# Cross-attention and expert FFN on 8 cores: row maxima subtracted by matmuls onto the turned scores, score units in pairs, both weight parts made by GpSimd

## The edit

The subtraction in SBUF is gone from all three engines. After a quad's four maxima VectorE splits them into a high and a low part (`split_max`), TensorE turns these into rows (`turn_max`), ScalarE copies the rows to SBUF (`keep_max`), and `less_max` adds their negative to the four banks with the turned, unshifted scores by eight matmuls of 32 rows and 256 columns. The exponentials wait for that. There are four banks for turned scores instead of two, three for scores, and the later stages use banks of these. Scores are issued for two units at once (the first three together), in alternating strips. `weigh(3)` is one call, not two. GpSimd makes both parts of the weights. `find_rows` makes the constants once.

```diff
+            def high_weights(p):                     # now on GpSimd
+                cols = gate_up_of(p)
+                pool.wait_ge(gate_up_loaded[p >= SECOND_LOAD], 16)
+                nc.gpsimd.tensor_copy(gate_up_high[:, cols], gate_up_t[:, cols]).then_inc(weights_high, 1)
...
-            shift(0)
...
-            low_weights(4)
+            for p in range(PARTS):
+                high_weights(p)
+                low_weights(p)
             rsqrt2(0)
...
+                for n in range(2):
+                    for u in units:
+                        groups, r = heads_of(u)
+                        t, rows = tile_of(u), slice(r * ROWS, (r + 1) * ROWS)
+                        last = nc.tensor.matmul(score_banks[u % 3][:, n * S:(n + 1) * S], q_pack[rows, groups[n], t * P:(t + 1) * P],
+                                                k_pack[rows, groups[n], :], start=True, stop=True)
...
             def turn(u):
-                for engine in HEADS_ON[SHIFT_ON[u]]:
-                    pe.wait_ge(shifted[engine], shifted_before(engine, u))
+                pe.wait_ge(maxed, maxed_before(u))
...
-                    pe.wait_ge(exps_done, u - 1)
+                    pe.wait_ge(exps_done, u - PER_QUAD + 1)
...
+            def turn_max(q):
+                pe.wait_ge(max_split, q + 1)
...
+                nc.tensor.transpose(ps_o[:, 0:P], max_parts[:, q, :].bitcast(f32), ident[:]).then_inc(max_turned, 1)
+
+            def less_max(q):
+                pe.wait_ge(max_rows_ready, q + 1)
...
+                for n in range(2):
+                    for r in range(PER_QUAD):
+                        rows = slice(r * ROWS, (r + 1) * ROWS)
+                        last = nc.tensor.matmul(ps_e[r][:].rearrange("p (k n s) -> p k n s", k=TT, n=2)[:, :, n, :], less_row[rows, n, :],
+                                                max_rows[rows, q, :].unsqueeze(1).to_broadcast([ROWS, TT, P]), start=False, stop=(n == 1))
+                        if n == 1:
+                            last.then_inc(scored, 1)
...
             # TensorE's list
+            scores(0, 1, 2)
             lay_keys(1)
             lay_queries(1)
+            turn(0)
             scores(3)
...
+            turn(3)
+            turn_max(0)
+            scores(6, 7)
+            less_max(0)
+            turn(4)
+            scores(8, 9)
...
+            scores(14, 15)
+            turn(11)
+            less_max(2)
+            weigh(1)
             turn_o(0)
+            turn(12)
+            turn_max(3)
+            turn(13)
             turn_o(1)
+            turn(14)
             turn_back(0)
+            turn(15)
+            less_max(3)
             project_o(0)
+            weigh(2)
             turn_x(0)
             turn_o(2)
-            weigh(3, range(EARLY))
-            weigh(3, range(EARLY, PER_QUAD))
+            weigh(3)
             route(0)
...
+            def keep_max(q):
+                act.wait_ge(max_turned, q + 1)
+                nc.scalar.copy(max_rows[:, q, :], ps_o[:, 0:P]).then_inc(max_rows_ready, 1)
 
             def exps(u):
+                act.wait_ge(scored, u + 1)
+                nc.scalar.activation(prob[:, u].rearrange("p k n s -> p (k n s)"), ps_e[u % PER_QUAD][:], ACT.Exp).then_inc(exps_done, 1)
...
             # ScalarE's list, its end
+            keep_max(3)
+            exps(12)
             keep_o_t(0)
+            exps(13)
             keep_o(2)
             exps(14)
+            exps(15)
             keep_x2(0)
...
+            def split_max(q):
+                quad = mx[:, PER_QUAD * q:PER_QUAD * (q + 1), :]
+                parts = max_parts[:, q].rearrange("p (r c) -> p r c", c=ROWS)
+                high, low = parts[:, :, 0:4:2], parts[:, :, 1:4:2]
...
+                nc.vector.tensor_copy(high, quad).then_inc(max_high, 1)
+                dve.wait_ge(max_high, q + 1)
+                nc.vector.tensor_tensor(low, quad, high.bitcast(f32), ALU.subtract).then_inc(max_split, 1)
...
             # VectorE's list
+            find_rows()
             maxima(0)
...
+            split_max(2)
             maxima(12)
             maxima(13)
+            maxima(14)
+            maxima(15)
+            split_max(3)
+            over_sums(0)
             over_sums(1)
             residual(0)
```

More of the change, by code:

```diff
@@ L45 @@
 QUADS = UNITS // PER_QUAD
[L47 to L51, removed]
 ROUTED_PART = 2 * P
@@ L68, in heads_of @@
     return range(u % PAIRS // PER_QUAD * 2, u % PAIRS // PER_QUAD * 2 + 2), u % PER_QUAD
[L71 to L77, removed]
 def maxed_before(u, n=1):
@@ L158, in build @@
         v_ext = sb("v_ext", [P, TT, H, ROWS])
-        sco = sb("sco", [P, UNITS, 2, S])
+        masked = sb("masked", [P, UNITS, 2, S])
         mx = sb("mx", [P, UNITS, 2])
-        prob = sb("prob", [P, UNITS, 2, TT, P])
+        prob = sb("prob", [P, UNITS, TT, 2, P])
+        max_parts, max_rows = sb("max_parts", [P, QUADS, P], f32r), sb("max_rows", [P, QUADS, P], f32r)
+        row_of, less_row = sb("row_of", [P, 2]), sb("less_row", [P, 2, P], f32r)
         o_raw = sb("o_raw", [P, QUADS, 2, P])
@@ L192, in pb @@
             return es.enter_context(nc.psum_tensor(name, [P, 512], f32))
[L194 to L208, removed]
+        score_banks = [pb(f"ps_s{n}") for n in range(3)]
+        ps_e = [pb(f"ps_e{r}") for r in range(PER_QUAD)]
+        ps_o = pb("ps_o")
+        ps_chain = score_banks[1:3]
+        ps_xn, ps_q = [ps_o[:, 0:P], score_banks[1][:, 0:P]], [score_banks[0][:, 0:P], score_banks[1][:, 0:P]]
+        ps_k, ps_v = ps_e[2][:, 0:S], ps_o[:, 0:TT * D]
+        ps_keys = ps_e[0:2]
+        ps_queries = [ps_e[3][:, 0:2 * P], ps_e[2][:, 0:2 * P], ps_e[3][:]]
+        gate_up_banks = [score_banks[0], *ps_e[0:3]]
+        turn_banks = [ps_e[3], ps_o]
         ps_down = [(bank[:, 0:D], bank[:, D:2 * D]) for bank in ps_chain]
@@ L224, in build @@
         scores_done, maxed = sem("scores_done"), sem("maxed")
-        shifted = {"P": sem("shifted_pool"), "A": sem("shifted_act"), "D": sem("shifted_dve")}
-        turned, exps_done = sem("turned"), sem("exps_done")
+        parts_zeroed, rows_found, less_row_ready = sem("parts_zeroed"), sem("rows_found"), sem("less_row_ready")
+        max_high, max_split, max_turned, max_rows_ready = sem("max_high"), sem("max_split"), sem("max_turned"), sem("max_rows_ready")
+        scored, exps_done = sem("scored"), sem("exps_done")
         weighted, o_kept, o_turned = sem("weighted"), sem("o_kept"), sem("o_turned")
@@ L292, in _ @@
             nc.gpsimd.tensor_tensor(rstd1[:], var1[:], neg_half[:], ALU.pow).then_inc(rstd1_ready, 1)
[L294 to L299, removed]
             def rsqrt2(t):
@@ L305, in rsqrt2 @@
                     .then_inc(rstd2_ready, 1)
+            nc.gpsimd.memset(max_parts[:].bitcast(f32), 0.0).then_inc(parts_zeroed, 1)
             pool.wait_ge(mid_loaded, 16)
@@ L325, in weigh_hidden @@
                     .then_inc(hid_weighted[i], 1)
-            shift(0)
[L329 to L341, removed]
+            for p in range(PARTS):
+                high_weights(p)
+                low_weights(p)
             rsqrt2(0)
-            low_weights(3)
-            low_weights(4)
             rsqrt2(1)
@@ L382, in lay_queries @@
                 if n == 2:
-                    pe.wait_ge(queries_ready[1], 1)
+                    pe.wait_ge(queries_ready[0], 1)
                 for m, g in enumerate(groups):
@@ L412, in project_v, with scores @@
                 last.then_inc(v_done, 1)
[L414 to L420, removed]
+            def scores(*units):
+                for u in units:
+                    if u >= 3:
+                        pe.wait_ge(maxed, maxed_before(u - 3))
+                    if u < PAIRS and u % PER_QUAD == 0:
+                        pe.wait_ge(keys_ready[u // PER_QUAD], 1)
+                        pe.wait_ge(queries_ready[u // PER_QUAD], 1)
@@ L421, in scores @@
                     if u == PAIRS:
                         pe.wait_ge(queries_ready[2], 1)
[L423 to L428, removed]
@@ L430, in turn @@
-            def turn(u):
-                for engine in HEADS_ON[SHIFT_ON[u]]:
-                    pe.wait_ge(shifted[engine], shifted_before(engine, u))
-                if u < 2:
-                    pe.wait_ge(keys_ready[u], 1)
-                else:
-                    pe.wait_ge(exps_done, u - 1)
+                for n in range(2):
+                    for u in units:
+                        groups, r = heads_of(u)
[3 more added lines that the diff above has]
+                        if n == 1:
+                            last.then_inc(scores_done, 1)
@@ new lines, in turn @@
+            def turn(u):
+                pe.wait_ge(maxed, maxed_before(u))
+                if u == 0:
+                    pe.wait_ge(keys_ready[0], 1)
+                elif u == 1:
+                    pe.wait_ge(keys_ready[1], 1)
+                elif u == 2:
+                    pe.wait_ge(queries_ready[1], 1)
```

(193 more changed lines are left out.)

4 lines of the change are left out of this document (removed).

## The program it belongs to

```python
# one core: x [256,128], ctx [256,128], mask [256,256], 16 heads of 8, everything float32
q, k, v = heads(layernorm(x) @ w_q.T + b_q), heads(ctx @ w_k.T + b_k), heads(ctx @ w_v.T + b_v)
scores = q @ k.T / sqrt(8) + mask                 # [16 heads, 256 queries, 256 keys]
x = x + merge(softmax(scores) @ v) @ w_o.T + b_o
z = layernorm(x)
w = route(sigmoid(z @ router.T), e_bias)          # 2 of 4 groups, then 4 of 16 experts, scaled by 2.5
shared = (silu(z @ sg.T) * (z @ su.T)) @ sd.T     # width 128
routed = sum_e w[:, e] * ((silu(z @ gate[e].T) * (z @ up[e].T)) @ down[e].T)   # width 64 each
return x + shared + routed
```

## Baseline

| | |
|---|---|
| time of three executions | 52.87, 56.76 and 56.78 us (median 56.76) |
| span of the profiled execution | 51.4 us on the slowest core, 51.0 to 51.4 on the eight |
| granted TensorE clock | 1.00 on core 2, the slowest |
| attention units, first scores to last `weigh` | 10.0 to 33.2 us of the span |

### Profiler output for the unedited kernel

The page is one execution under the profiler, slowest core; times in us unless marked ns, Lnnn a source line. Parts: engine busy times, 40 slices in busy tenths (PEclk is TensorE's granted clock), DMA queues, the critical chain, the costliest instruction groups (busy, mean ns, idle before and its releaser), DMA issues.

```text
span 51.4 us, 1163 instructions; the slowest of 8 cores (51.0 to 51.4 us)
## 1 busy us (share of the span) xinstructions
PE 46.0 (89%) x385; PEld 35.0 (68%) x385; DVE 37.9 (74%) x178; ACT 28.6 (56%) x68; POOL 23.8 (46%) x38
## 2 busy tenths in 40 slices
PE   3999789999999999999999769999979999989900
PEld 1334548786876778777779468895848889968900
DVE  1898644379997999999899936166999698987020
ACT  4700266236966974993889729069548649064200
POOL 4980550009934580799995589700046200280000
DMA  0593999981000000000000000000000000001001
GB/s 0 140 222 90 323 335 289 319 305 79 0 6 0 0 13 0 0 0 0 0 0 13 0 0 0 0 0 6 0 0 0 13 0 0 0 0 41 16 0 51
DMA packets 1158, 2.91 MB, mean 57 GB/s; under 512 B 128, under 2 KB 512, under 8 KB 1152
## 3 DMA queue, kind: packets, MB, share of 16 engines
q1 hardware_dynamic: 1152, 2.84, 19.6%
HBM read 2.70 MB, written 0.13 MB: 55 GB/s over the span
## 4 chain that ended last, share of the span: by engine, by line
PE 59%; DVE 16%; DMA 9%; ACT 7%; issue 4%; SPq 1%; DVEq 0%
PE ps_t L442 13%; DMA front_sb<-front 9%; PE ps_o L459 7%; PE ps_s L426 7%; PE ps_chain L553 7%; DVE sco L887 3%; DVE sco L880 3%; ACT L734 2%; PE ps_o L538 2%; PE ps_w L362 2%; PE ps_chain L390 2%; PE ps_w L538 2%; PE ps_chain L387 2%; PE ps_w L426 2%; ACT g_act L734 2%
## 5 line engine op out<-in xcount | busy, mean ns | idle before, releaser
L298 POOL TENSOR_TENSOR sco<-sco,mx 128x512 f32<-128x512 f32 (+1 forms) x11 | 10.2, 934 | 7.5 <-DVE mx L880 7.4
L703 ACT ACTIVATE prob<-ps_t 128x512 f32<-128x512 f32 (+1 forms) x18 | 9.5, 549 | 3.2 <-PE ps_t L442 3.0
L442 PE MATMUL ps_t<-ident,sco 128*128 128x128 f32 x64 | 9.8, 281 | 0.1
L880 DVE CUSTOM_DVE_ANT_0 sco<-ps_s,mid_sb 128x256 f32<-128x256 f32 x22 | 8.2, 417 | 1.2 <-PE ps_w L426 0.8
L442 PEld LDWEIGHTS ps_t<-ident,sco 128*128 128x128 f32 x64 | 6.9, 141 | 1.6 <-issue 0.8
L316 POOL TENSOR_TENSOR gate_up_low<-gate_up_t,gate_up_high 128x512 fp32r<-128x512 f32 (+1 forms) x5 | 5.8, 1176 | 1.3 <-ACT gate_up_high L722 1.3
L357 PE MATMUL ps_s<-zeros 128*128 128x512 bf16 (+1 forms) x14 | 5.2, 535 | 0.9 <-POOL zeros L276 0.9
L887 DVE TENSOR_SCALAR sco<-sco,mx 128x256 f32<-128x256 f32 x9 | 5.2, 610 | 0.0
L459 PE MATMUL ps_o<-prob,v_ext 128*32 128x128 f32 x128 | 5.1, 276 | 0.0
L324 POOL TENSOR_TENSOR hid_w<-hid,e_w 128x256 f32<-128x256 f32 x4 | 2.6, 670 | 5.2 <-DVE hid L1009 5.2
L553 PE MATMUL ps_chain<-down_t,hid_t 128*128 128x128 f32 x36 | 4.9, 275 | 0.0
(11 more groups left out here) (142 smaller groups left out, 98.8 us busy)
## 6 DMA issues: line engine op xcount, KB each, us to landing
gate_up_t<-w_gate_up SPq DMA_DIRECT2D x1, 768.0 KB, 8.8
down_t<-w_down SPq DMA_DIRECT2D x1, 576.0 KB, 9.8
mid_sb<-middle SPq DMA_DIRECT2D x1, 528.0 KB, 5.3
gate_up_t<-w_gate_up SPq DMA_DIRECT2D x1, 384.0 KB, 6.7
front_sb<-front SPq DMA_DIRECT2D x1, 257.0 KB, 4.4
x_in<-x SPq DMA_DIRECT2D x1, 128.0 KB, 2.1
out<-y_sb SPq DMA_DIRECT2D x2, 64.0 KB, 1.9
```

The source lines that it names most:

```text
L298: nc.gpsimd.tensor_tensor(sco[:, u, at], sco[:, u, at], mx[:, u, at].unsqueeze(2).to_broadcast([P, len(heads), S]), ALU.subtract).then_inc ...
L442: last = nc.tensor.transpose(ps_t[u % 2][:, at:at + P], sco[:, u, n, k * P:(k + 1) * P], ident[:])
L703: last = nc.scalar.activation(prob[:, u, at].rearrange("p n k s -> p (n k s)"), ps_t[u % 2][:, at.start * S:at.stop * S], ACT.Exp, scale=sign)
L880: nc.vector.tensor_tensor_reduce(out=sco[:, u, n, :], in0=score_banks[u % 3][:, n * S:(n + 1) * S], in1=mask_sb[:, t, :], scale=1.0, scala ...
```

## Expected

The prediction took TensorE to bound the attention from 10 to about 25 us, then VectorE. Its terms, -1.6 - 1.7 + 2.4 + 0.5 + 0.8, summed to +0.4 us: likeliest 57.2 us, range 52.8 to 58.6 us.

## Measured

New time over old: 1.0955, so slower.

The changed kernel takes 57.93 us (median of four executions, 57.59 to 58.28). Against the 52.87 us of the kernel before the ratio is 1.0955 with a 95% interval of 1.0801 to 1.1109: slower. Three of the four executions of the kernel before took 56.73 to 56.78 us and are left out of the ratio, because in later executions of it every time from 56.69 us up had one to three cores at a granted TensorE clock of 0.85 to 0.91, while the changed kernel has a core at 0.94 or less in each of its four executions.

What follows compares the result with a forecast made beforehand.

Steps and rivals of the forecast that it cites:

- the removed shift on VectorE: In the attention, nine shifts of 610 ns each, about 3% of the chain of waits, were to take 1.6 us off.
- scores in pairs: In the attention's scores, four more pairs of units at 0.43 us each were to save 1.7 us of TensorE.
- the 32 matmuls: Matmuls of 256 columns added on TensorE: 3.8 us at 0.12 us each, perhaps half in alternating strips, taken as 2.4 us.
- four turns of maxima: Turns added on TensorE, at the 0.13 us one block takes, were to cost 0.5 us.
- the barrier of a quad: A quad's first exponential waits for its last turn, so ScalarE stands still at boundaries: 0.8 us beyond TensorE's added work.
- the weights leaving ScalarE: The weights' high parts leave ScalarE, which had gaps, so the prediction gave this nothing.
- the step that TensorE bounds this stretch: From 10 to about 25 us of the span, the chain of waits was to run from one TensorE matmul to the next.
- the slow case: The 32 matmuls don't overlap (1.4 us more) and boundaries cost ScalarE a us more: 58.5 us; chance of slower 0.32.

## Review

### Why the prediction was wrong

The main cause of the measured 57.93 us against 52.87 us is a stretch from 15 to 18 us in which TensorE waits for VectorE and in which a core then loses its clock. With twelve idle matmuls put into the waits the kernel took 55.37 us, so 2.56 of the 5.06 us are the lowered clock. With GpSimd's weight work held back until the last maxima were split, and no idle matmuls, it took 54.39 us and no clock fell either: 1 us more is VectorE standing still for GpSimd, on the slowest core. The last 1.5 us are the order and the work of the change itself.

The prediction summed five terms to +0.4 us. The spans of cores that were disturbed neither by the clock nor by GpSimd give sizes to set beside them: 51.0 us before, 48.9 with the subtraction left out, 49.8 with the quad's barrier put back alone, 52.4 with all of the change and GpSimd held back. Two assumptions behind the sum cost more than any of its terms was off, and they come after these.

- It took 1.6 us off for the removed shift on VectorE, read from its share of the chain of waits. This is the step that failed within the sum. Going from 51.0 to 48.9 us gives 2.1 us for the shift, the pairs and the rest of the new order together, and pairs alone were worth 1.35 in another kernel, so the shift gave about 0.75. That is an estimate by difference; no run took the shift away alone. The trace of the kernel before had said so: from 10 to 38 us TensorE waited once, for 0.8 us. While the chain ran through VectorE from 25 to 29 us, TensorE was busy 1.00 of each us behind it, so little more than that wait could be won there. TensorE's wait in the kernel before (line, releaser, us in total, times, longest):

```profile
PE ps_chain L485 <- DVE xc L929: 0.8, 1, 0.8
```

- It took 1.7 us off for scores in pairs. With the pairs undone, and GpSimd held back in both, the kernel was 1.35 us longer. Right in mechanism and nearly in size.
- It put on 2.4 us for the 32 matmuls and 0.5 us for four turns of maxima. Eight matmuls in alternating strips took 0.44 us of TensorE, 1.8 us for all, but the splits, copies and waits about them, which it had not priced, bring the work of the subtraction to 2.6 us (49.8 to 52.4 us), for 2.9 forecast. The total is near because what was left out is about as large as what was put on too much.
- It put on 0.8 us for the barrier of a quad. With the barrier put back alone, 0.9 us.

With these sizes the sum is -0.75 - 1.35 + 2.6 + 0.9 = +1.4 us. It meets the spans, 51.0 to 52.4, because it is made of their differences, so that it agrees proves nothing further. In the time, 5.06 us were measured for 0.4 summed: about 1.1 us of this miss lies in the sum (54.39 against 52.87 us) and 3.5 us outside it, in two steps that failed:

- That GpSimd's gaps were free was said nowhere, but the sum assumed it: the weights leaving ScalarE were given nothing, and what they would meet on GpSimd was not asked. In the changed kernel GpSimd is busy almost without a gap from 10 to 18.4 us, just when VectorE must split the first quad's maxima. Two instructions of eight elements took 0.81 and 0.51 us on one core, 0.97 and 0.51 on another, as little as 0.30 and 0.17 on a third, and 0.17 us each with GpSimd idle. On the third core another instruction, the bias of the router, met GpSimd and took 1.25 us. With it failed the step that TensorE bounds this stretch: on core 0 the chain of waits runs through VectorE from 10.4 to 17.3 us, with GpSimd held back only from 15.9 to 17.0. The kernel before had the same collision in its shifts, in a place where TensorE had other work. The prediction priced them at 610 ns each, but that is a mean over single instructions of 341 to 1246 ns, with the median at 344 (min, median and max ns of the nine):

```profile
L887 DVE TENSOR_SCALAR sco<-sco,mx x9: 341/344/1246, 17.5 to 27.8; 128x256 f32<-128x256 f32 x9
```

- That a wait of TensorE costs only its own length was assumed too, and this was the larger part. TensorE had been busy throughout from 15 to 18 us; now it was busy 1.88 of 3 us, its clock was granted at 0.50 for 6.8 us behind it, and the core was 3 us longer. The Trainium skill tells in "TensorE: Matmul & The Clock Gate", section "Part 1: The HAM clock gate (the "warmup" mystery)", that the chip sets TensorE's clock by how busy it has lately been, at full or at half rate. The trace agrees in both levels, 1.00 and 0.50.

The range, 52.8 to 58.6 us, holds 57.93, but by luck: it was drawn around 56.8 us, by their times executions of the kernel before in which a core of its own had lost its clock. Its upper end does not follow from its terms either: the slow case adds 1.4 and 1 us to 57.2, which is 59.6 and not 58.5 us. The kernel before lost a core's clock in ten of fourteen later executions and took 56.69 to 58.18 us in them; set beside its usual 56.7 us the change costs only 1.2 us, and the 5.06 us hold against its 52.87 us. Where in the kernel before the clock falls stays open, as no profile of such an execution was taken. Also open is why one core loses its clock and another, with the same 1.88 us, does not.

### What to carry to other kernels

A share of the chain of waits is not what removing it wins; ask how long the bounding engine truly waited in that stretch, here 0.8 us in a stretch of five that the chain gave to VectorE. Here a short VectorE instruction on the critical path from SBUF to SBUF took as long as what was left of GpSimd's instruction, so keep GpSimd idle around such an instruction (giving the few elements to another engine was not tried). And where a change puts waits into TensorE's busiest stretch, look at the granted clock of every core: idle matmuls in the waits are a small test, and here they won back half of the loss.

### What the runs showed of the hardware

A VectorE instruction of 8 or 16 elements per partition, from SBUF to SBUF, took between 0.17 and 1.28 us, by what GpSimd was doing; the maxima, with one operand in PSUM, took 0.41 to 0.43 us beside it in every case. Only one core of eight, a different one from execution to execution and once two, lost its clock in the changed kernel, always to a mean of 0.935 to 0.940 over the span, and once another to 0.969; four executions with the waits filled, four with GpSimd held back, four without subtraction and four with the barrier alone show none under 0.995. Holding GpSimd back is no guarantee: of two further kernels with GpSimd held back, run on another chip, one with the pairs undone had a core at 0.94 in two of four executions, and one with a copy moved ahead had two cores at 0.968 in two of four. Matmuls of 32 rows in alternating strips ended every 0.055 us (eight in 0.44), where two of one unit took 0.43 together.
